# A gated linear attention block with a low-rank feed-forward: front by halves of 256 tokens, first rank of the second block by pairs

## The diff under test

The low rank weight w1 is sent once (16 columns, not 32), and w2 as 16 rows, which TensorE copies to 128 partitions by a product with a tiled identity. The first half of own's tokens is asked for ahead of wk. The low rank and the high part of the key projection are issued by halves of 256 tokens, with small batches of warm-up products between them; the wk rest product of pre stands ahead of `gate_z(PRE)`. VectorE now makes the rest of wk and norms the last two own tiles; the own gate's logits stand behind the first third of the query projection. In the second block the first rank takes two tiles at once, each on 64 of the 128 output rows; ScalarE rounds its result, VectorE takes the rest, and adds eps to the variance in GpSimd's place.

```diff
 SCALE = float(dk) ** -0.5
 
 
-W1_AT, W2_AT = 0, KC * LOW
-ZB_AT = W2_AT + DK
+W1_AT = 0
+ZB_AT = KC * R
 NW_AT = ZB_AT + MC
 SMALL = NW_AT + 1
 
...
         pack = sb("pack", P, SMALL)
-        w1 = pack[:, W1_AT:W2_AT].rearrange("p (k g r) -> p k g r", k=KC, g=1).to_broadcast([P, KC, GROUPS, LOW])
-        w2 = pack[:, W2_AT:ZB_AT]
+        w1 = pack[:, W1_AT:ZB_AT].rearrange("p (k g r) -> p k g r", k=KC, g=1)
+        w2_rows, w2, spread = sb("w2_rows", R, DK), sb("w2", P, DK), sb("spread", R, P // R, R)
         gate_bias, norm_w = pack[:, ZB_AT:NW_AT], pack[:, NW_AT:SMALL]
 
-        w1_split, w2_split = sb("w1_split", P, KC, GROUPS, LOW, dtype=F32R), sb("w2_split", P, DK, dtype=F32R)
+        w1_split, w2_split = sb("w1_split", P, KC, 2 * GROUPS, R, dtype=F32R), sb("w2_split", P, DK, dtype=F32R)
         raw = {"wk": sb("wk", P, KC, DK), "wq": sb("wq", P, KC, DK), "wv": sb("wv", P, KC, DV), "wg": sb("wg", P, KC, DV),
                "wo": sb("wo", P, HEADS, D)}
...
-                for h, arrived in enumerate(x_in[g]):
+                for h in hs:
                     js = slice(h * n, (h + 1) * n)
-                    sp.dma_start(x[g][:, js, :], src[:, js, :]).then_inc(arrived, 16)
+                    sp.dma_start(x[g][:, js, :], src[:, js, :]).then_inc(x_in[g][h], 16)
 
             def load(name, dst, src):
                 sp.dma_start(dst, src).then_inc(in_of[name], 16)
 
-            load_tokens(PRE, x_pre)
+            load_tokens(PRE, x_pre, range(NT))
+            load_tokens(OWN, x_own, (0,))
             load("wk", raw["wk"][:, :, :], wk_d)
-            load_tokens(OWN, x_own)
+            load_tokens(OWN, x_own, (1,))
             load("wq", raw["wq"][:, :, :], wq_d)
             load("wv", raw["wv"][:, :, :], wv_d)
...
             pool.wait_ge(w2_hi, 1)
+            pool.wait_ge(w2_taken, 1)
             for group in range(1, GROUPS, 2):
                 rows = slice(group * LOW, (group + 1) * LOW)
                 pool.tensor_tensor(w2_split[rows, :], w2[rows, :], w2_split[rows, :].bitcast(F32), ALU.subtract).then_inc(w2_lo, 1)
             pool.wait_ge(w2_lo, GROUPS // 2)
             norm_rstd(OWN, (0, 1))
             norm_rstd(OWN, (2, 3))
-            pool.wait_ge(shift_done, 2)
-            weight_lo("wk")
+            pool.wait_ge(xn_rest, 2)
             weight_lo("wq")
             pool.wait_ge(after_done, MC)
...
 
-                pool.wait_ge(mv2_done, j + 1)
-                pool.tensor_tensor(var2[:, j:j + 1], mv2[:, j, 1:2], eps[:, 0:1], ALU.add).then_inc(var2_done, 1)
                 pool.wait_ge(var2_done, j + 1)
                 pool.tensor_tensor(rstd2[:, j:j + 1], var2[:, j:j + 1], neg_half[:, 0:1], ALU.pow).then_inc(rstd2_done, 1)
...
-
-            def take_xT(g):
-
-                for i in range(len(XT_BANKS[g])):
+            act.dma_start(w2_rows[:, :], w2_d).then_inc(in_of["w2"], 16)
+
+            def take_xT(g, bs):
+
+                for i in bs:
                     act.wait_ge(xT_ps[g], i + 1)
                     normed, t = normed_T(g, i)
...
 
-            def first_low_again(j):
-                t = slice(j * P, (j + 1) * P)
-                act.wait_ge(pT_hi, j + 1)
+            def first_low_high(pair):
+                act.wait_ge(p_ps, pair + 1)
+                for i in range(2):
+                    j = 2 * pair + i
+                    act.activation(pT[0:RF, j * P:(j + 1) * P], banks[P_BANK[pair]][i * RF:(i + 1) * RF, 0:P], ACT.Copy).then_inc(pT_hi, 1)
+
+            def first_low_again(pair):
+                t = slice(pair * PT, (pair + 1) * PT)
+                act.wait_ge(pT_hi, 2 * pair + 2)
                 act.activation(pT_one[0:RF, t], pT[0:RF, t].bitcast(F32), ACT.Copy).then_inc(pT_again, 1)
 
             def gelu(pair, bs):
@@ -389,21 +396,24 @@
                 act.activation(flat(split[name][0][:, :, :]), flat(raw[name][:, :, :]), ACT.Copy).then_inc(hi_of[name], 1)
 
             act.wait_ge(in_of["small"], 16)
-            act.activation(w1_split[:, :, :, :], w1, ACT.Copy).then_inc(w1_hi, 1)
-            act.activation(w2_split[:, :], w2, ACT.Copy).then_inc(w2_hi, 1)
+            act.activation(w1_split[:, :, :, :], w1.to_broadcast([P, KC, 2 * GROUPS, R]), ACT.Copy).then_inc(w1_hi, 1)
             act.activation(neg_bias[:, :], gate_bias, ACT.Copy, scale=-1.0).then_inc(neg_done, 1)
+            take_xT(PRE, (0,))
+            act.wait_ge(w2_ps, 1)
+            act.activation(w2_split[:, :], banks[W2_BANK][:, 0:DK], ACT.Copy).then_inc(w2_hi, 1)
+            act.activation(w2[:, :], banks[W2_BANK][:, 0:DK], ACT.Copy).then_inc(w2_taken, 1)
+            weight_hi("wk")
+            take_xT(PRE, (1,))
+            norm((0, 1))
+            take_low(PRE)
             act.activation(norm_scale[:, :], norm_w, ACT.Copy, scale=float(dv) ** 0.5).then_inc(norm_scaled, 1)
-            weight_hi("wk")
-            take_xT(PRE)
-            norm((0, 1))
-            norm((2, 3))
-            take_low(PRE)
+            take_xT(OWN, (0,))
             weight_hi("wq")
-            take_xT(OWN)
+            take_xT(OWN, (1,))
             act.wait_ge(neg_done, 1)
             soft_gates(PRE)
+            take_low(OWN)
             weight_hi("wv")
-            take_low(OWN)
             soft_gates(OWN)
             act.preload_act_table_set("exp_and_others")
             act.wait_ge(after_zero, 1)
...
             for m in range(MC):
+                take_values(m)
                 act.wait_ge(cum_done, 2 * NT * (m + 1))
                 act.activation(enb[:, m, :, :], cum[:, m, :, :], ACT.Exp, scale=1.0 / GATE_NORM).then_inc(enb_done, 1)
-                take_values(m)
                 act.activation(eb[:, m, :, :], cum[:, m, :, :], ACT.Exp, scale=-1.0 / GATE_NORM).then_inc(eb_done, 1)
+            take_values(2)
             for b in range(2):
                 act.wait_ge(kh_tok_ps, b + 1)
                 act.activation(flat(kh_tok[0][:, 2 * b:2 * b + 2, :]), banks[KH_TOK_BANK[b]][:, :], ACT.Copy).then_inc(kh_tok_hi, 1)
-            take_values(2)
             take_values(3)
             act.preload_act_table_set("silu_and_others")
             weight_hi("v1")
...
@@ -451,15 +461,13 @@
             act.preload_act_table_set("gelu_apprx_tanh_and_others")
             take_x2nT(0)
             take_x2nT(1)
+            first_low_high(0)
             first_low_again(0)
+            take_x2nT(2)
+            gelu(0, range(4))
+            take_x2nT(3)
+            first_low_high(1)
             first_low_again(1)
-            gelu(0, (0,))
-            take_x2nT(2)
-            gelu(0, (1, 2))
-            take_x2nT(3)
-            first_low_again(2)
-            gelu(0, (3,))
-            first_low_again(3)
             gelu(1, range(4))
 
         @block.vector
...
+            dve.wait_ge(w1_hi, 1)
+            dve.tensor_tensor(w1_split[:, :, 1::2, :], w1.to_broadcast([P, KC, GROUPS, R]), w1_split[:, :, 1::2, :].bitcast(F32), ALU.subtract).then_inc(w1_lo, 1)
+            norm(PRE, (0, 1), 1, xn_done[PRE])
             norm_moments(PRE, (2, 3))
-            norm(PRE, (0, 1), 1)
-            dve.wait_ge(w1_hi, 1)
-            dve.tensor_tensor(w1_split[:, :, :, R:], w1[:, :, :, R:], w1_split[:, :, :, R:].bitcast(F32), ALU.subtract).then_inc(w1_lo, 1)
-            norm(PRE, (2, 3), 2)
-            rest_xT(PRE, (0,))
+            norm(PRE, (2, 3), 2, xn_done[PRE])
             norm_moments(OWN, (0, 1))
-            rest_xT(PRE, (1,))
+            rest_xT(PRE, (0, 1))
+            norm_shift((0, 1), 1)
             norm_moments(OWN, (2, 3))
-            norm_shift((0, 1), 1)
-            norm_shift((2, 3), 2)
+            dve.wait_ge(hi_of["wk"], 1)
+            dve.tensor_tensor(flat(split["wk"][1][:, :, :]), flat(raw["wk"][:, :, :]), flat(split["wk"][0][:, :, :]).bitcast(F32),
+                              ALU.subtract).then_inc(lo_of["wk"], 1)
             low_rest(PRE)
+            norm(OWN, (2, 3), 2, xn_rest)
             rest_xT(OWN, (0, 1))
             dve.wait_ge(consts, 1)
-            for m in range(MC):
-                scan_after(m)
+            scan_after(0)
             low_rest(OWN)
+            scan_after(1)
             dve.tensor_copy(flat(xn_split[0][:, :, :]), flat(xn[PRE][:, :, :])).then_inc(xn_hi, 1)
             weight_hi("wg")
             for m in range(MC):
...
                 dve.wait_ge(rstd2_done, j + 1)
                 dve.tensor_scalar(x2n[:, j, :], x2[:, j, :], mv2[:, j, 0:1], rstd2[:, j:j + 1], ALU.subtract, ALU.mult).then_inc(x2n_done, 1)
 
-            def first_low(j):
-                t = slice(j * P, (j + 1) * P)
-                dve.wait_ge(p_ps, j + 1)
-                dve.tensor_copy(pT[:, t], banks[P_BANK[j]][:, 0:P]).then_inc(pT_hi, 1)
-                dve.wait_ge(pT_hi, j + 1)
-                dve.tensor_tensor(pT[RF:, t], banks[P_BANK[j]][RF:, 0:P], pT[RF:, t].bitcast(F32), ALU.subtract).then_inc(pT_done, 1)
+            def first_low(pair):
+                for i in range(2):
+                    j = 2 * pair + i
```

(180 more changed lines are left out.)

2 lines of the change are left out of this document (added).

## The program it belongs to

```
n  = layernorm(x)
q, k, v, g = n @ Wq, n @ Wk, n @ Wv, n @ Wg            # 256, 256, 512, 512
gk = log_sigmoid(n @ gk_w1 @ gk_w2 + gk_b2) / 16       # rank 16
per head (4) and chunk, B = cumsum(gk):
  A = tril((q exp(B) scale) (k exp(-B))^T)
  o = A v + (q exp(B) scale) H ;  H = exp(B_last) H + (k exp(B_last - B))^T v
o  = o / rms(o) * norm_w * g * sigmoid(g) ;  x = x + o @ Wo
h  = gelu(layernorm(x) @ U1 @ V1 + b1)                 # 256 -> 64 -> 1024
x  = x + h @ U2 @ V2 + b2                              # 1024 -> 64 -> 256
```

## Baseline

| | |
|---|---|
| time, median of 3 runs (lowest, highest) | 79.92 us (78.72, 80.35) |
| profiled execution | 79.08 us, span of its slowest core 77.3 us |
| spans of the 8 cores | 75.1 to 77.3 us |
| granted TensorE clock | 1.0 on six cores, 0.994 on two |
| busy: TensorE, VectorE, ScalarE, GpSimd | 69.7 (90%), 48.2 (62%), 42.3 (55%), 28.3 us (37%) |
| HBM read, written | 4.75 MB, 0.52 MB |
| DMA landing, median: x_pre quarter (128 KB), packed small weights (161.5 KB), wk (256 KB) | 3.6, 3.6, 6.8 us |

### Its profile

One profiled execution on the slowest core, in us unless ns is written; L12 is line 12 of the kernel. 1 busy time (PEld: TensorE's weight loads), 2 busy tenths in 40 slices (PEclk: granted clock), 3 DMA queues, 4 the chain that ended last, 5 costly groups with the idle time before them and its releaser, 6 DMA issues.

```text
span 77.3 us, 1352 instructions; the slowest of 8 cores (75.1 to 77.3 us)
## 1 busy us (share of the span) xinstructions
PE 69.7 (90%) x480; PEld 58.4 (75%) x480; DVE 48.2 (62%) x121; ACT 42.3 (55%) x99; POOL 28.3 (37%) x52
## 2 busy tenths in 40 slices
PE   4999457977999999999999999999999999999940
PEld 4999334736788888798899898788997987677620
DVE  0060669418979999998170889397996894140460
ACT  5040053599738997899860005998429347548000
POOL 5604158766074039920000000887025306920000
PEclk9999999999999999999999999999999999999999
DMA  0856999999700000000000000000000000000043
GB/s 3 232 141 155 269 307 282 335 354 193 176 11 0 8 0 4 4 4 0 0 8 0 0 0 0 0 0 0 8 0 0 0 0 0 0 8 0 0 144 128
DMA packets 3111, 5.37 MB, mean 69 GB/s; under 512 B 352, under 2 KB 1888, under 8 KB 3104
## 3 DMA queue, kind: packets, MB, share of 16 engines
q1 hardware_dynamic: 2960, 5.11, 23.6%
q10 hardware_dynamic: 144, 0.17, 0.7%
HBM read 4.75 MB, written 0.52 MB: 68 GB/s over the span
## 4 chain that ended last, share of the span: by engine, by line
PE 73%; DVE 6%; ACT 2%; POOL 1%; issue 1%; POOLq 0%
PE bank L739 8%; PE bank L696 5%; PE bank L832 5%; PE bank L917 5%; PE bank L698 5%; PE bank L697 5%; PE bank L872 4%; PE bank L790 4%; PE bank L907 3%; PE bank L842 3%; PE bank L808 3%; PE bank L887 3%; PE bank L925 3%; PE bank L859 2%; PE bank L908 2%; PE bank L850 2%
## 5 line engine op out<-in xcount | busy, mean ns | idle before, releaser
L930 PE MATMUL bank<-zeros 128*128 128x128 f32 x42 | 7.8, 369 | 1.1 <-POOL zeros L246 1.1
L930 PEld LDWEIGHTS bank<-zeros 128*128 128x128 f32 x42 | 7.6, 282 | 1.1 <-POOL zeros L246 1.1
L363 ACT ACTIVATE sq<-bank 128x128 f32<-128x128 f32 x16 | 4.2, 292 | 7.5 <-PE bank L842 7.4
L307 POOL TENSOR_TENSOR meansq<-ssq,eps_sum 128x4 f32<-128x4 f32 x4 | 0.8, 202 | 15.5 <-ACT sq L363 15.5
L474 DVE BATCH_NORM_STATS2 stats_pre<-x_pre 128x6 f32<-128x256 f32 x4 | 1.7, 419 | 7.1 <-DMA x_pre<-x_pre_dram 7.1
L619 DVE SCALAR_TENSOR_TENSOR gate<-bank,rrms,gate 128x128 f32<-128x128 f32 x16 | 4.5, 345 | 1.9 <-POOL rrms L309 1.3
L597 DVE COPY_PREDICATED probs<-causal,bank 128x512 f32<-128x512 uint32 x4 | 2.7, 734 | 4.5 <-PE bank L832 2.5
L907 PE MATMUL bank<-lowT_own,v_hi 128*128 128x256 f32 x16 | 4.2, 298 | 0.0
L309 POOL TENSOR_TENSOR rrms<-meansq,neg_half 128x4 f32<-128x4 f32 x4 | 4.0, 1008 | 0.3
L872 PE MATMUL bank<-wo,wg 128*128 128x256 f32 x16 | 4.1, 380 | 0.0
L832 PE MATMUL bank<-vals,probs 128*128 128x128 f32 x32 | 4.1, 281 | 0.0
(11 more groups left out here) (177 smaller groups left out, 208.5 us busy)
## 6 DMA issues: line engine op xcount, KB each, us to landing
x_pre<-x_pre_dram SPq DMA_DIRECT2D x4, 128.0 KB, 3.6
x_own<-x_own_dram SPq DMA_DIRECT2D x2, 256.0 KB, 7.3
wv<-wv_dram SPq DMA_DIRECT2D x1, 512.0 KB, 8.8
wg<-wg_dram SPq DMA_DIRECT2D x1, 512.0 KB, 10.6
wo<-wo_dram SPq DMA_DIRECT2D x1, 512.0 KB, 10.3
v<-v_dram SPq DMA_DIRECT2D x1, 512.0 KB, 12.4
out<-x_pre SPq DMA_DIRECT2D x4, 128.0 KB, 1.9
wk<-wk_dram SPq DMA_DIRECT2D x1, 256.0 KB, 6.8
```

Of the source, the lines that this page charges most:

```text
L363: s = act.activation(sq[:, hh, e], banks[SCORE_BANK[pair][hh]][:, e], ACT.Square, accum_out=ssq[:, j, 2 * m + hh:2 * m + hh + 1])
L930: mm(banks[WARM_BANK][:, 0:P], zeros[:, :], zeros[:, :], start=True, stop=True)
```

## On the chip

Run time went down by 1.2%.

The changed kernel took 77.97 us (median of 4 runs, 77.83 to 78.17), the kernel before 79.62 us (4 runs, 78.72 to 80.35). Disturbed runs left out, the ratio is 0.9884 with a 95% interval of 0.9842 to 0.9926: 1.2% faster, some 0.9 us. The profiled execution took 77.95 us; its slowest core has a span of 76.2 us, against 77.3 us. The profiled execution of the kernel before was a late one: the median of its eight spans is 76.5 us, and that of 304 spans from 38 later executions 76.2 us. For the changed kernel the two are 75.65 us and 75.55 us (32 spans). So the two traces side by side overstate the gain by some 0.2 us.

A forecast was written before the change was run, and what follows sets the result against it. TensorE was taken to bound the kernel, busy for 69.7 of 77.3 us. The terms 0.9 + 0.3 + 0.2 - 0.3 + 0.9 - 0.3 summed to 1.7 us, so about 78.2 us, with a range of 76.8 to 79.7.

The forecast's parts named there:

- the product moved into a wait: In the front, the rest product of wk fills TensorE's wait for the low rank: 0.9 us gained.
- halves (0.3): In the front, splitting the low rank lets its first half fall into the token waits: 0.3 us gained.
- earlier data (0.2): Packed weights ahead of the tokens shrink from 161.5 KB to some 18 KB, so the last pre quarter may land earlier: 0.2 us.
- extra products (-0.3): Ten extra warm-up products less three at the start, and one for w2, mostly in idle time: 0.3 us lost.
- after the front TensorE hardly pauses: After the pre gate's logits TensorE hardly pauses before the tail, so work taken off it and filled front idle time count.
- 0.9 us saved: In the second block, paired first ranks take 0.44 us a pair in place of 0.88: 0.9 us over two pairs.
- 0.3 us given back: In the second block, ScalarE's rounding and the longer chain to the hidden layer cost some 0.3 us.
- The stated way to no gain: In the front, ten gap warm-ups at 0.37 us put 3.7 us on 3.3 us of waiting, delaying transposes and VectorE: 80.0 us.

## Afterwards

### Why the prediction was right, and its sum twice too large

- **The time was right, the gain too large.** 78.2 us was forecast with a range of 76.8 to 79.7 us, and 77.97 us was measured. But the sum was 1.7 us, and the ratio of 0.9884 (0.9842 to 0.9926) says 0.9 us; by the medians of the cores the last products start 0.83 us earlier, 0.65 us of it before the second block. Some 0.2 us of that belongs to a late execution of the kernel before: over all executions the median span of a core is 76.2 us before and 75.55 us after, 0.65 us less. The first four runs of the kernel before, 78.72 to 80.35 us, differ by more than the gain. So it was partly luck that the time came within 0.2 us of the forecast: the forecast started from a median of 79.92 us, and later runs of the kernel before have medians of 78.64 us (25 runs) and 78.83 us (13 runs).

- **The main cause is the product moved into a wait, and this step was right.** The forecast put 0.9 us on it: the pre product with the rest of wk runs while TensorE would wait for the pre low rank and the last own tiles. With that product alone put back the kernel took 78.82 us against 78.64 us before the change, a ratio of 1.0012 (0.9976 to 1.0048), and the stretch from the pre logits to the output projection grew from 39.42 to 40.35 us, by 0.93 us. Without it, the rest of the change gains nothing that can be measured. The delay goes through both engines: the own low rank comes later, and with it VectorE's scans (0.97 us) and TensorE's first product with wv (0.99 us).

- **The start moved as forecast in sum, not in its parts.** The terms for halves (0.3), earlier data (0.2) and extra products (-0.3) came to 0.2 us; the pre logits came 0.61 us earlier (16.20 for 16.81 us), some 0.2 us of it from the late execution before. The first transposes gained 1.38 us, for two reasons. VectorE no longer waits for the moments of the last quarters ahead of the first norm (before, on core 3, the factors for that norm were there at 6.75 us and it ran at 9.06 us), so that this norm starts 0.93 us earlier (median 6.46 for 7.39 us). And three fewer products with zeros stand at the start: on three cores of the kernel before the transposes followed these products without a wait for VectorE. Whether the tokens also landed earlier, to which the forecast gave 0.2 us, is not separated by any run. The key products nevertheless began 0.97 us later; 0.54 us of that are the products with zeros, as the run without them shows. The logits were still earlier: from the first key product to them the median core took 4.33 us in place of 5.57 us, as half of the low rank is done by then and the wait of 0.9 us for VectorE is filled.

- **The step that failed: after the front TensorE hardly pauses, so that what it gains there comes through.** The 0.61 us and the 0.93 us make 1.5 us, and 0.65 us came through. From the pre logits to the output projection TensorE has a product of 0.93 us less to do, yet that stretch takes 39.42 us where it took 39.46 us before. Most of the loss is a new wait of 0.56 us for GpSimd's rest of wv: with that rest released one scan earlier the stretch up to the first product with wv took 7.56 us for 8.20 us. But the output projection moved by 0.05 us only (0.15 us counted from the pre logits), because TensorE's transposes then waited for VectorE's decayed keys; with the scans ahead of VectorE's roundings too, it moved by 0.15 us.

- **VectorE's path to the keys got later, though VectorE gets to its last steps earlier.** The keys had come 0.64 us later with the change, 27.76 for 27.12 us, and the transposes now follow their end by 0.2 us in place of 0.8 us. VectorE's new work in the front is not the reason: VectorE reaches its two roundings 0.35 us earlier than before (21.32 for 21.67 us, medians) and leaves them 0.64 us later. GpSimd's subtraction for the rest of wv waits for the second long scan, which now stands behind the rest of the own low rank and ends at 21.41 us in place of 20.52 us; so the subtraction ends at 24.24 us in place of 23.01 us, and a rounding of VectorE is held until it ends. No run puts that scan back alone, so this last link is read from the traces and not shown by a run. The two paths, TensorE's through the rest of wv and VectorE's to the keys, end within 0.2 us of each other, so that shortening the first alone gains next to nothing.

- **The second block: mechanism right, size wrong.** Forecast were 0.9 us saved and 0.3 us given back. A pair took 0.59 and 0.49 us of issue where 0.44 us was forecast. The four first ranks had taken 0.45, 0.44, 0.72 and 0.64 us up to the next product, 2.25 us, so 1.17 us were saved; the stretch from the output projection to the last products shrank only from 14.96 to 14.78 us. So 1.0 us came back, and 0.75 us of it have a name: 0.30 us of wait for VectorE's rest of the last pair, 0.21 us until ScalarE had copied the second transposed tile, and 0.24 us for a transpose that stood inside the hidden products and now stands ahead of them. With the second block alone changed the ratio was 0.9986 (0.9945 to 1.0027). The saving was 1.2 us for 0.9 us forecast, the return 1.0 us for 0.3 us.

- **The stated way to no gain rested on a wrong price.** It took 0.37 us for a product with zeros in a gap. They cost 0.22 us, 0.67 us for three, and one of the ten had stood in the gaps before. They do hold the second pre transposes, which came 0.69 us earlier without them, but the median core of the trace gained just 0.08 us at the end (the cores that kept their clock, over all executions, up to 0.25 us). And they are worth their place: without them two of eight cores fell to 1.2 GHz in the front and lost 0.9 and 2.0 us, the kernel took 78.72 us, a ratio of 0.9958 (0.9908 to 1.0007). That interval touches the changed kernel's, but the lost clock and the longer front stand on the same two cores of the trace. Over all executions a core's mean clock fell below 0.985 in 28 of 80 cases without these products and in none of 176 with them and the product of wk moved. The forecast did not have this term on either side.

- **How much of the gain is kept clock stays open.** The kernel before showed such a lower clock in 80 of 304 cases, and in 28 of its 38 executions the slowest core was one of these. They took 76.7 us (median), the other cores 76.0 us, and the changed kernel, which had none, 75.55 us. But a core that gets its tokens late also leaves TensorE idle longer: with the second block alone changed, the three cores with a lower clock started their first transposes at 8.69 to 8.97 us, the other five at 7.45 to 8.84 us, and lost nothing up to the pre logits (5.38 us from the first key product, as at full clock). So the difference of 0.7 us can be the late tokens, the clock, or both. It is no rival for the moved product: with that product put back the clock was kept outside one execution, and the kernel still took 78.82 us against 77.97 us.

### What to carry to other kernels

Look for work that depends on nothing late and put it into the wait; that, and not less work, was the gain here. Before you count it to the end, follow the other engines up to the next place where their paths meet: VectorE's keys were done 0.8 us before TensorE asked for them, and 0.2 us after the change. An engine's path can also get longer with no work added to it, when the one that holds it starts later. A gap in the matrix engine's work can be priced twice, once as idle time and once as clock, and the second shows only in some cores of some executions, so count the granted clock over many of them.

### What was not expected of the hardware

**Some VectorE instructions beside GpSimd's wait until GpSimd's ends.** VectorE and then GpSimd on core 4 of the changed kernel:

```profile
20.07 0.69 DVE L510 TENSOR_TENSOR lowT_own<-bank,lowT_own 64x512 fp32r<-64x512 f32 x1 [0.48 <-ACT lowT_own L341]
20.79 1.22 DVE L515 TENSOR_TENSOR_SCAN after<-one,soft 128x512 f32<-128x512 f32 x1
21.93 0.67 DVE L548 CAST xn_pre_hi<-xn_pre 128x1024 fp32r<-128x1024 f32 x1
22.52 2.89 DVE L477 CAST wg_hi<-wg 128x1024 fp32r<-128x1024 f32 x1
25.33 0.28 DVE L523 TENSOR_TENSOR_SCAN cum<-one,soft 128x64 f32<-128x64 f32 x1
```

```profile
22.09 2.76 POOL L267 TENSOR_TENSOR wv_lo<-wv,wv_hi 128x1024 fp32r<-128x1024 f32 x1 [4.12 <-DVE after L515]
```

The rounding of wg ends at 25.41 us, 0.56 us after GpSimd's subtraction at 24.85 us, and takes 2.89 us where the same form took 0.67 us just ahead of it. All eight cores show 2.88 or 2.89 us. GpSimd, begun beside VectorE's rounding, takes 2.76 us for 2.40 us. In the kernel before it was the other rounding, 1.88 us in the place of 0.67 us, as core 3 shows (VectorE, then GpSimd):

```profile
22.09 0.69 DVE L502 TENSOR_TENSOR lowT_own<-bank,lowT_own 64x512 fp32r<-64x512 f32 x1 [0.43 <-ACT lowT_own L340]
22.82 1.88 DVE L536 CAST xn_pre_hi<-xn_pre 128x1024 fp32r<-128x1024 f32 x1
24.62 0.68 DVE L469 CAST wg_hi<-wg 128x1024 fp32r<-128x1024 f32 x1
```

```profile
21.74 2.40 POOL L265 TENSOR_TENSOR wv_lo<-wv,wv_hi 128x1024 fp32r<-128x1024 f32 x1 [2.77 <-DVE after L507]
```

Not every instruction is held: the rest of the own low rank, with one input in PSUM, lies inside GpSimd's subtraction here and takes the same 0.69 us as without it. With GpSimd's work released earlier and the scans first it was a scan of 64 columns, 1.23 us for 0.26 us, that ended at 23.55 us, when GpSimd's work had ended at 23.39 us. In these cases the next rounding or scan pays for what is left, and reordering only picks which. The Trainium skill, "SBUF — State Buffer", section "Who interferes with whom", states that VectorE and GpSimd share a pair of ports, that VectorE's casts in the two-port modes contend for it, and so do its instructions with two inputs in SBUF when GpSimd's reads SBUF, and that the one that comes second is blocked until the first has ended. By that rule, the trace agrees, with the numbers above.

**The clock fell on some cores after a stretch with much idle time.** With the second block alone changed, core 2's TensorE was busy for 0.67 and 1.03 us of two stretches of 2.00 us, with no wait over 1.3 us, and then ran at the granted 0.50. Five cores with the same program kept 1.00. The Trainium skill, "TensorE: Matmul & The Clock Gate", section "What's actually happening", has the two levels, 1.2 GHz for an idle engine and 2.4 GHz for a busy one; the two granted levels in the windows agree with it. The three cores that fell there lost nothing up to the pre logits, while two cores of the changed front without its products with zeros lost 0.9 and 2.0 us. So a lost clock costs what the path that it lies on has no slack for.
